# 14 depthwise taps on VectorE, 6 on GpSimd, which adds VectorE's second chain

**Trace summary.** How to read it: one execution, slowest core, us unless ns; L and a number is a source line. 1 busy time by engine, 2 the same in 40 slices (tenths; PEclk the granted TensorE clock), 3 DMA queues, 4 the chain that set the end, 5 groups by cost and what they waited for, 6 DMA issues and landing times.

```text
span 532.6 us, 8971 instructions; the slowest of 8 cores (527.2 to 532.6 us)
## 1 busy us (share of the span) xinstructions
PE 480.3 (90%) x2868; PEld 417.0 (78%) x2868; DVE 321.7 (60%) x862; ACT 298.8 (56%) x625; POOL 294.6 (55%) x366
## 2 busy tenths in 40 slices
PE   4488888888889879999999999999999999999981
PEld 2377777777778779998888888888888888888981
DVE  8579999999999583274345536444743464252443
ACT  4368988889989574543544354435434443544530
POOL 6978888887555213544465354536453644454541
PEclk9679999999999898999999999999999999999995
DMA  8542455554323323011002100110210020001010
GB/s 213 130 126 68 116 127 123 125 124 108 80 62 91 90 65 86 1 39 41 0 2 69 40 0 28 51 40 1 44 36 22 2 61 1 0 1 39 2 40 22
DMA packets 33675, 30.84 MB, mean 58 GB/s; under 512 B 5499, under 2 KB 27899, under 8 KB 33629
## 3 DMA queue, kind: packets, MB, share of 16 engines
q1 hardware_dynamic: 33629, 30.27, 22.6%
HBM read 16.15 MB, written 6.89 MB: 43 GB/s over the span
## 4 chain that ended last, share of the span: by engine, by line
PE 70%; DVE 17%; issue 3%; DMA 3%; POOL 3%; ACT 3%; SPq 1%; DVEq 0%; POOLq 0%; ACTq 0%
PE bank L662 26%; PE bank L675 26%; DVE conv L897 5%; DVE nscore L939 4%; PE bank L613 3%; PE bank L582 3%; PE bank L514 3%; PE bank L639 2%; PE bank L552 2%; ACT prob L779 2%; PE bank L565 1%; PE bank L642 1%; DMA relu_d<-relu 1%; DVE room L924 1%; DVE attended L953 1%
## 5 line engine op out<-in xcount | busy, mean ns | idle before, releaser
L1175 POOL TENSOR_TENSOR room<-x_in,h_hi 128x504 fp32r<-128x504 f32 (+2 forms) x112 | 140.2, 1251 | 158.0 <-ACT x_in L825 81.0
L822 ACT ACTIVATE h_hi<-bank,vecs 128x504 fp32r<-128x504 f32 (+2 forms) x112 | 72.1, 643 | 172.9 <-PE bank L662 172.9
L675 PE MATMUL bank<-h_hi,w2h 128*128 128x504 f32 (+2 forms) x224 | 82.9, 370 | 0.1
L675 PE MATMUL bank<-room,w2h 128*128 128x504 f32 (+2 forms) x224 | 82.9, 370 | 0.0
L675 PE MATMUL bank<-h_hi,w2l 128*128 128x504 f32 (+2 forms) x224 | 82.8, 370 | 0.0
L825 ACT ACTIVATE x_in<-bank,vecs 128x504 f32<-128x504 f32 (+2 forms) x112 | 71.2, 636 | 0.0
L582 PE MATMUL bank<-vt,probt 98*98 98x98 f32 x576 | 63.3, 254 | 0.0
L779 ACT ACTIVATE prob<-nscore,nmax 98x196 f32<-98x196 f32 x144 | 57.9, 452 | 4.9 <-DVE nmax L939 3.9
L662 PE MATMUL bank<-room,w1h 128*128 128x504 f32 x192 | 59.9, 393 | 0.0
L582 PEld LDWEIGHTS bank<-vt,probt 98*98 98x98 f32 x576 | 57.3, 171 | 0.0
L552 PE MATMUL bank<-room 128*98 128x392 f32 x72 | 31.6, 438 | 25.4 <-DVE nmax L939 20.7
(11 more groups left out here) (122 smaller groups left out, 908.0 us busy)
## 6 DMA issues: line engine op xcount, KB each, us to landing
x_in<-in_xa SPq DMA_DIRECT2D x12, 294.0 KB, 5.0
room<-room SPq DMA_DIRECT2D x24, 147.0 KB, 2.5
room<-room SPq DMA_DIRECT2D x36, 98.0 KB, 2.0
relu_d<-relu SPq DMA_DIRECT2D x18, 147.0 KB, 3.8
proj_in<-relu_d SPq DMA_DIRECT2D x9, 168.0 KB, 2.9
y<-in_xr SPq DMA_DIRECT2D x9, 168.0 KB, 3.2
out<-r SPq DMA_DIRECT2D x9, 168.0 KB, 2.3
y<-in_xr SPq DMA_DIRECT2D x6, 196.0 KB, 3.0
```

The source lines that it names most:

```text
L675: mm = pe.matmul(acc[c][:, 0:T], w[:, f, c * P:(c + 1) * P], x[:, (p * FB + f) % HRING, 0:T], start=f == 0 and n == 0, stop=f == FB - 1 an ...
L822: act.activation(h_hi[:, b % HRING, 0:T], hid[f % 2][:, 0:T], ACT.Gelu, bias=col("b1", f)).then_inc(a_g, 1)
L1175: pool.tensor_tensor(h_lo[:, b % HRING, 0:T], h_f[b % 3][:, 0:T], h_hi[:, b % HRING, 0:T].bitcast(F32), ALU.subtract).then_inc(g_hl, 1)
```

**Old kernel.**

- time, median of 3: 533.58 us
- profiled execution: time; span of its slowest core: 534.43 us; 532.6 us
- busy PE, VectorE, ScalarE, GpSimd over the span: 480.3, 321.7, 298.8, 294.6 us
- busy VectorE, PE, ScalarE, GpSimd from 100 to 120 us: 19.03, 17.71, 18.08, 16.73 us
- chain of waits: share of PE, VectorE, GpSimd: 70%, 17%, 3%
- first product of the MLP on PE: 199.43 us

**Computes.**

```python
for i in range(NH):                       # 4 heads, windows of 14x14
    if i > 0:
        feat = feat + chunks[i]
    q, k, v = jnp.split(_conv1x1(feat, Wqkv[i], bqkv[i]), [16, 32], axis=1)
    q = depthwise_5x5(q, Wdw[i]) + bdw[i] # 25 taps
    attn = softmax(q^T k * SCALE + bias[i])
    feat = v attn^T
    feats.append(feat)
src2 = _conv1x1(relu(concat(feats)), Wproj, bproj)
x = layernorm(src + src2)
x = layernorm(x + fc2(gelu(fc1(x))))
```

**Modification.** From the second turn on VectorE computes 14 taps and GpSimd 6, and GpSimd also adds VectorE's even chain to its sum, so VectorE's q split has one addition in place of two. In the first turn VectorE has 18 taps and GpSimd 2, with the joining as before. The padded q in SBUF and GpSimd's sum are double, ScalarE writes the copy for GpSimd ahead of the one for VectorE, and the bias table's sign is turned behind the first q split. The weight pieces are spread over the turns as 3, 2, then 1 each, and 3 in the last turn, with 3 staging buffers in place of 4. Stored relu outputs have a semaphore for each turn, and the load of the projection's first tile awaits only the stores of its own group.

```diff
-DVE_TAPS, POOL_TAPS = 15, 5
-TAPS_BY = {-1: 7, 0: 11, 1: DVE_TAPS}
 ACT_TAPS_AT = (-2, -1, -1, 0, 1)
+ACT_TAPS = len(ACT_TAPS_AT)
+TAPS_BY = {-1: 9, 0: 14, 1: 18}, {-1: 6, 0: 10, 1: 14}
+POOL_TAPS = 2, 6
 Q_SPLIT_AT = 3
-ACT_TAPS = len(ACT_TAPS_AT)
-POOL_ORDER = [("own", 0), ("own", 1)]
-for tap_number in range(max(POOL_TAPS - 2, ACT_TAPS)):
-    POOL_ORDER += [("act", tap_number)] if tap_number < ACT_TAPS else []
-    POOL_ORDER += [("own", tap_number + 2)] if tap_number + 2 < POOL_TAPS else []
-CONV_STEPS, POOL_STEPS = DVE_TAPS + 2, 2 * POOL_TAPS - 1 + ACT_TAPS
+PIECES_AT = [3, 2] + [1] * (TURNS - 3) + [3]
...
         self.last = self.head == HEADS - 1
+        self.taps_by, self.pool_taps = TAPS_BY[t > 0], POOL_TAPS[t > 0]
+        self.dve_taps = max(self.taps_by.values())
+        assert self.dve_taps + self.pool_taps + ACT_TAPS == TAPS
+        self.joined = t > 0
+        self.conv_steps = self.dve_taps + (1 if self.joined else 2)
+        self.pool_order = [("own", 0), ("own", 1)]
+        for n in range(max(self.pool_taps - 2, ACT_TAPS)):
+            self.pool_order += [("act", n)] if n < ACT_TAPS else []
+            self.pool_order += [("own", n + 2)] if n + 2 < self.pool_taps else []
+        self.pool_order += [("vector", 0)] if self.joined else []
+    def added_by(self, kind, n):
+        before = self.pool_order[:self.pool_order.index((kind, n)) + 1]
+        return sum(2 if k == "own" and m else 1 for k, m in before)
+    def conv0(self):
+        return sum(t.conv_steps for t in ALL_TURNS[:self.t])
+    def pool0(self):
+        return sum(t.added_by(*t.pool_order[-1]) for t in ALL_TURNS[:self.t])
+    def pool_end(self):
+        return self.pool0() + self.added_by(*self.pool_order[-1])
...
-        qpad = sb("qpad", [P, PADW, PADW])
-        conv = [sb(f"conv{b}", [P, N]) for b in range(2)]
-        conv_pool, tap = sb("conv_pool", [P, N]), sb("tap", [P, N])
+        qpad = sb("qpad", [P, 2, PADW, PADW])
+        conv_room = sb("conv_room", [P, 3 * N])
+        conv = [conv_room[:, N * b:N * (b + 1)] for b in range(2)]
+        conv_pool, tap = [sb(f"conv_pool{b}", [P, N]) for b in range(2)], conv_room[:, 2 * N:3 * N]
...
-        s_rf = [sem(f"relu_stored{b}") for b in range(2)]
+        s_rf = [sem(f"relu_stored{t}") for t in range(TURNS - GROUPS)]
...
-        stage = [t[:, 0:PIECE] for t in (*z, r, sq)]
+        stage = [t[:, 0:PIECE] for t in (z[1], r, sq2)]
...
                 if t.t == TURNS - 1:
-                    for n in range(2):
-                        await_(s_rf[n], 32 * ((TURNS - GROUPS + 1 - n) // 2))
                     store_last(0)
+                    for i in range(HEADS - 1):
+                        await_(s_rf[GROUPS * i], 32)
                     await_(s_rl[0], 32)
                     load_proj(0)
...
             def copy_q(t):
                 act.wait_ge(p_q, t.t + 1)
+                src = win(front[:, 0:N])
+                if t.t >= 2:
+                    act.wait_ge(g_conv, ALL_TURNS[t.t - 1].pool0())
+                act.activation(qpad[:, t.t % 2, 2:2 + WR, 2:2 + WR], src, ACT.Identity, bias=col("bq", t.head)).then_inc(a_q, 1)
                 if t.t >= 1:
                     act.wait_ge(v_qs, 2 * t.t)
-                src = win(front[:, 0:N])
                 act.activation(padded(2 * QROW + 2), src, ACT.Identity, bias=col("bq", t.head)).then_inc(a_qp, 1)
-                if t.t >= 1:
-                    act.wait_ge(g_conv, t.t * POOL_STEPS)
-                act.activation(qpad[:, 2:2 + WR, 2:2 + WR], src, ACT.Identity, bias=col("bq", t.head)).then_inc(a_q, 1)
...
-                        to = q_total if k == DVE_TAPS - 2 else out
+                        to = q_total if k == t.dve_taps - 2 and not t.joined else out
...
             def q_split(t):
-                done = t.t * CONV_STEPS + DVE_TAPS
+                done, rest = t.conv0() + t.dve_taps, conv[(t.dve_taps - 1) % 2][:, :]
                 dve.wait_ge(v_conv, done)
-                dve.tensor_tensor(q_total, q_total, conv[0][:, :], ALU.add).then_inc(v_conv, 1)
-                if t.t == 0:
-                    nb = nbias[:, :, :, :].rearrange("p a b c -> p (a b c)")
-                    dve.wait_ge(s_tab, 48)
-                    dve.tensor_scalar(nb, nb, -1.0, None, ALU.mult).then_inc(s_setv, 1)
-                dve.wait_ge(v_conv, done + 1)
-                dve.wait_ge(g_conv, (t.t + 1) * POOL_STEPS)
-                dve.tensor_tensor(q_total, q_total, conv_pool[:, :], ALU.add).then_inc(v_conv, 1)
-                dve.wait_ge(v_conv, done + 2)
+                if t.joined:
+                    dve.wait_ge(g_conv, t.pool_end())
+                    dve.tensor_tensor(q_total, rest, conv_pool[t.t % 2][:, :], ALU.add).then_inc(v_conv, 1)
+                else:
+                    dve.tensor_tensor(q_total, q_total, rest, ALU.add).then_inc(v_conv, 1)
+                    dve.wait_ge(v_conv, done + 1)
+                    dve.wait_ge(g_conv, t.pool_end())
+                    dve.tensor_tensor(q_total, q_total, conv_pool[t.t % 2][:, :], ALU.add).then_inc(v_conv, 1)
+                dve.wait_ge(v_conv, t.conv0() + t.conv_steps)
                 if t.t >= 1:
                     dve.wait_ge(s_qst, t.t * 16 * PARTS)
                 dve.tensor_copy(q_hi[:, :], q_total).then_inc(v_qs, 1)
                 dve.wait_ge(v_qs, t.t * 2 + 1)
                 dve.tensor_tensor(q_lo[:, :], q_total, q_hi[:, :].bitcast(F32), ALU.subtract).then_inc(v_qs, 1)
+                if t.t == 0:
+                    nb = nbias[:, :, :, :].rearrange("p a b c -> p (a b c)")
+                    dve.wait_ge(s_tab, 48)
+                    dve.tensor_scalar(nb, nb, -1.0, None, ALU.mult).then_inc(s_setv, 1)
...
-                done = t.t * POOL_STEPS
+                done = t.pool0()
                 pool.wait_ge(a_q, t.t + 1)
                 if t.t == 0:
                     pool.wait_ge(s_setv, 1)
-                else:
-                    pool.wait_ge(v_conv, t.t * CONV_STEPS)
-                for kind, n in POOL_ORDER:
+                elif t.t >= 2:
+                    pool.wait_ge(v_conv, ALL_TURNS[t.t - 1].conv0())
+                for kind, n in t.pool_order:
                     if kind == "own":
-                        k = DVE_TAPS + n
-                        out, w = tap if n else conv_pool, col("dw", t.head * TAPS + k)
-                        pool.tensor_tensor(win(out[:, :]), tap_of(k), w.unsqueeze(2).broadcast_to([P, WR, WR]), ALU.mult).then_inc(g_conv, 1)
+                        k = t.dve_taps + n
+                        out, w = tap if n else conv_pool[t.t % 2], col("dw", t.head * TAPS + k)
+                        pool.tensor_tensor(win(out[:, :]), tap_of(t, k), w.unsqueeze(2).broadcast_to([P, WR, WR]), ALU.mult).then_inc(g_conv, 1)
                         if n:
-                            pool.wait_ge(g_conv, done + added_by("own", n) - 1)
-                            pool.tensor_tensor(conv_pool[:, :], conv_pool[:, :], tap[:, :], ALU.add).then_inc(g_conv, 1)
+                            pool.wait_ge(g_conv, done + t.added_by("own", n) - 1)
+                            pool.tensor_tensor(conv_pool[t.t % 2][:, :], conv_pool[t.t % 2][:, :], tap[:, :], ALU.add).then_inc(g_conv, 1)
+                    elif kind == "vector":
+                        pool.wait_ge(v_conv, t.conv0() + t.dve_taps - 1)
+                        pool.wait_ge(g_conv, done + t.added_by("vector", 0) - 1)
+                        pool.tensor_tensor(conv_pool[t.t % 2][:, :], conv_pool[t.t % 2][:, :], conv[t.dve_taps % 2][:, :], ALU.add).then_inc(g_conv, 1)
                     else:
                         pool.wait_ge(a_tap, t.t * ACT_TAPS + n + 1)
-                        pool.wait_ge(g_conv, done + added_by("act", n) - 1)
-                        pool.tensor_tensor(conv_pool[:, :], conv_pool[:, :], tap_act[n % 2][:, :], ALU.add).then_inc(g_conv, 1)
+                        pool.wait_ge(g_conv, done + t.added_by("act", n) - 1)
+                        pool.tensor_tensor(conv_pool[t.t % 2][:, :], conv_pool[t.t % 2][:, :], tap_act[n % 2][:, :], ALU.add).then_inc(g_conv, 1)
```

More of the change, by code:

```diff
@@ L123, in __init__ @@
         self.last = self.head == HEADS - 1
+        self.taps_by, self.pool_taps = TAPS_BY[t > 0], POOL_TAPS[t > 0]
[17 more added lines that the diff above has]
+        return self.pool0() + self.added_by(*self.pool_order[-1])
 ALL_TURNS = [Turn(t) for t in range(TURNS)]
-def added_by(kind, n):
-    before = POOL_ORDER[:POOL_ORDER.index((kind, n)) + 1]
-    return sum(1 if k == "act" or m == 0 else 2 for k, m in before)
 def front_of(step):
@@ L274, in build @@
         both = lambda name, shape, dt=F32: [sb(f"{name}{w}", shape, dt) for w in (1, 2)]
-        tsum = sb("tsum1", [P, TM]), relu[0][:, :, :].rearrange("p a n -> p (a n)")
+        tsum = conv_room, relu[0][:, :, :].rearrange("p a n -> p (a n)")
         tsum_hi, tsum_lo = both("tsum_hi", [P, TM], F32R), both("tsum_lo", [P, TM], F32R)
@@ L300, in build @@
```

(41 more changed lines are left out.)

**Forecast.** VectorE was taken as attention's busy engine, with GpSimd becoming the limit after the change. First turn, longer turns and attention's end summed as -2.0 + 1.8 - 1.7, -1.9 us, to 531.6 us, range 528.5 to 534.2.

**After the run.** The kernel now needs 1.6% more time.

The changed kernel takes 542.59 us (median of 4 runs, 540.8 to 543.43), the kernel before 533.47 us beside it. The ratio is 1.0161, with a 95% interval of 1.0142 to 1.0179: slower, and outside the forecast range. The profiled execution took 542.98 us.

What follows compares the result with a forecast made beforehand.

Steps and rivals of the forecast that it cites:

- +1.8 for eight longer turns: Steady attention turns: each of eight turns 0.23 us longer, losing 1.8 us in all.
- That GpSimd becomes the limit: Steady attention turn: GpSimd's chain of about 10.83 us gives its sum at 104.2 us, VectorE being ready at 103.2.
- The length of the turn: Steady attention turn: 3.36 + 0.1 + 10.83 makes 14.29 us, 0.23 longer than 14.06.
- the stretch from VectorE's read of the sum to GpSimd's next start: Between steady attention turns: 3.69 us before, 3.36 with the swapped copies.
- The first turn's gain: First attention turn: VectorE ready at about 15.4 us instead of 17.75, with 2.0 us kept at the third turn.
- Late products of ScalarE: Attention turns: products reach GpSimd's longer chain late by another 0.5 us a turn, giving 535.5 us; slower had chance 0.09.
- The gain at the end: Last attention turn: without the wait for a 4.15 us store, loads and GpSimd are ready 1.7 us earlier, about 174.2.

**Why the prediction was wrong.**

The forecast was 531.6 us (528.5 to 534.2); the time was 542.59, 1.6% over the kernel before. It was a sum of three terms: -2.0 us at the start, +1.8 for eight longer turns, -1.7 at the end of attention. By the medians of the cores they were +1.0, +5.0 and +1.0, which makes 7.0 us at the split of the projection's input; by the MLP's first product the slowest core had lost 9.1.

**The main cause.** One tap and one more sum lengthen GpSimd's chain from 8.92 to 10.77 us, and that chain is now the slowest part of the loop from turn to turn: VectorE waits 0.83 us for it in a steady turn, and the turn grew from 14.06 to 14.58 us. In the kernel before, GpSimd's sum lay ready 1.46 us before VectorE read it. With one tap taken back the kernel took 532.7 us, with the sum taken back 533.08 us; both in place cost 542.59.

**That GpSimd becomes the limit** was forecast, and holds: 10.83 us was forecast for its chain, 10.77 measured.

**The length of the turn** was forecast at 14.29 us, 0.23 over before; it grew by 0.52. The step that failed is the stretch from VectorE's read of the sum to GpSimd's next start, forecast at 3.36 us and measured at 3.70 (106.77 to 110.47 us). It holds VectorE's addition of GpSimd's sum, taken over at the 0.37 us of the kernel before, where one of its inputs lay in PSUM. The change makes both come from SBUF, and the moment it starts is the moment GpSimd, done with its sum, goes on to a weight split that reads SBUF: it takes 0.70 us. With the total kept in PSUM, and nothing else changed, it took 0.37, the stretch 3.37 by the median of the cores, the turn 14.25, close to the forecast, and the time was 538.09. So half of the loss came from this term and its aftermath. In the last turn, with GpSimd at rest, the addition took 0.37 us from SBUF too; both conditions are needed. The page "SBUF — State Buffer" of the Trainium skill, section "Who interferes with whom", says that a VectorE instruction with two SBUF inputs contends with a GpSimd instruction that reads SBUF, as its second input comes through a shared read interface; the 0.70 against 0.37 us here agree.

**The first turn's gain** was forecast as 2.0 us kept at the third turn. The first part came: VectorE's read of the sum moved from 18.21 to 15.50 us. But in the second turn GpSimd, held by three weight pieces, started its chain only 0.9 us earlier than before (21.02 and 21.95 us), and the chain was 1.9 us longer: the read came 0.5 us later than before, and in the third turn 1.0 us later. The step that failed charged the longer chain to eight steady turns, at 0.23 us each, and not to this place, where it cost more than the whole gain. By the forecast the third read would have come at 47.11 - 2.0 = 45.1 us; it came at 48.14 (medians of the cores). With the shorter chain of before and all the rest of the change, it came at 44.25, 2.9 us ahead of the kernel before: the gain is real, and the longer chain ate it.

**Late products of ScalarE**, for which GpSimd has to wait, were named as the way to a slower kernel and priced at half a microsecond a turn, 535.5 us; the forecast itself put them at nothing. They came, on top of the longer steady turn and in single turns: of the 72 turns between GpSimd's starts, from the third start on and over all 8 cores, 21 were more than 0.3 us over the median after, by 0.5 to 2.6 us, and 6 before. In each of the 21 GpSimd waited for such a product, 0.6 to 3.0 us. Together they are 3.4 us a core after, 0.6 before, and 0.9 with tap and sum both put back. In the third turn the chain of waits leads from GpSimd's late sum over the stacking of q by DMA, PE and ScalarE back to GpSimd. No run shows by itself that the later q is what makes the products late.

**The gain at the end** of 1.7 us did not come; that stretch lost about 1.0 us by the medians. The forecast took the wait for a 4.15 us store as the whole delay. In the kernel before, the relu that the next store needs was done only 0.26 us before that wait ended (167.62 and 167.88 us), so hardly anything was there to win; and on 6 of the 8 cores that store waited for its relu already. What the stretch lost is in the last turn, which grew from 13.40 to 14.57 us. The store itself also took longer, 3.92 us where it took 1.86. The change moves three weight pieces to just ahead of it, but with the same pieces there and VectorE joining its own chains it took 2.23 to 3.46 us over the cores, so the cause of that stays open.

**What to carry to other kernels.**

Before work goes from a busy engine to a less busy one, compare the receiver's chain within one turn with the moment at which its result is awaited, and not its busy share: here 55% busy over the span hid that the sum was ready only 1.46 us before its use. One tap more made GpSimd's chain 10.03 us long, the sum alone 9.86, both 10.77 (8.88 before, medians of the cores). Each half of the change fitted into that slack and both did not, so a bundle of moves is worth splitting into its corners. An operand that moves from PSUM to SBUF changes the price of the instruction that reads it, and that price is to be read from a trace in which GpSimd runs beside it.

**What the runs showed of the hardware.**

An addition of 128x196 float32 on VectorE took 0.37 us from PSUM and SBUF beside a running GpSimd, 0.37 from SBUF twice with GpSimd at rest, and 0.70 from SBUF twice when a GpSimd split had started 0.14 us before it. In the kernel with 15 and 5 taps it took 0.37 us from SBUF twice although a GpSimd split had started 0.47 us before it (100.96 and 101.43 us) and was recorded for another 0.15:

```profile
100.96 0.62 POOL L1162 TENSOR_SCALAR w2h<-z 128x512 fp32r<-128x512 f32 x1
```

How far the two overlap matters, and not only whether they do. Over all 8 cores of this kernel and of the changed one, the additions that started 0.13 to 0.42 us behind such a split took 0.70 to 0.42 us, and all 102 of them ended 0.83 to 0.85 us after the split's start: one that started 0.25 us behind took 0.58, one 0.35 behind 0.48. So the delay is as long as what is left of a hold of 0.83 - 0.37, some 0.47 us from the split's start, of the 0.62 recorded. This is an estimate, and spans on GpSimd are rough.
